# Layer 1 of a deformable-convolution kernel: three taps gathered and six interpolated, with GpSimd's pauses ahead of every second tile

## The chip, the cores and the metric

The kernel runs on all 8 cores of one Trainium2 chip. Each core makes a quarter of the rows of one of the two images of the output. The metric is the time of the slowest core in device microseconds, of which the median of the runs counts.

## What is computed

Two layers, each a normalisation and a deformable convolution, each added to its input. The change touches the second layer alone. For each output pixel and each of nine taps a 3x3 convolution gives an offset and a gate; the normalised image is sampled at that place (bilinear, four corner pixels), multiplied by the gate, and the nine samples of 32 channels are folded by a 32x(32x9) product.

```python
offset = conv2d(x, w_p, b_p, padding=1)             # 2 x 9 offsets a pixel
m = sigmoid(conv2d(x, w_m, b_m, padding=1))         # 9 gates a pixel
p = offset + p_0 + p_n                              # place of pixel, tap
x_off = (g_lt * gather(q_lt_x, q_lt_y) + g_rb * gather(q_rb_x, q_rb_y)
         + g_lb * gather(q_lt_x, q_rb_y) + g_rt * gather(q_rb_x, q_lt_y))
x_off = x_off * m                                   # 9 samples a pixel
out = conv2d(x_off as a (3h, 3w) image, w_conv, stride=3)
x = x + out                                         # the layer's input is added
```

## The kernel before

A core has 1024 pixels in layer 1: `NG1` = 2 groups g of `TT` = 4 tiles t of 128 pixels. "Tile n" below is tile t = n mod 4 of group n // 4.

A sample is made in one of two ways. The first `GT` = 4 taps are *gathered*: the core writes a table of its image to HBM (`table1`, a row holds the four corner pixels of a place, 128 floats), and for each tile and tap GpSimd issues one indirect DMA (`gather`, line 522) that fetches 128 rows by 128 indices into `got1[g][t]`. VectorE multiplies by the corner weights (`weigh_corners`, line 1494), and TensorE adds the four corners by transposing into one PSUM region (line 1073). The other `DT` = 5 taps are *interpolated*: TensorE multiplies columns of the image (`xcol`) with hat weights in x (`chat`), which gives 11 candidate rows a pixel in PSUM (`interpolate`, line 1050); VectorE multiplies these with hat weights in y (`weigh_rows`, line 1368) into `vprod` and `vlast`, adds halves of the rows (lines 1375 and 1378), and TensorE transposes and sums the rest (lines 1063 and 1066). Interpolation takes two taps at a time, a *pair*: the four taps 4 to 7 make two pairs a tile. Tap 8 of an even tile and of the odd tile behind it share a third pair, so even tiles have three pairs and odd ones two (`pairs_of`), 10 a group. `vlast` holds the third pair of both tiles.

Each engine works through its own queue in the order of the program, and waits on semaphores.

- GpSimd (`fetch1`, line 548): for each tile it waits until the four gathers of the tile before have landed (`arrived`), then issues four. Group 1 also waits for its indices.
- VectorE (`apply_weights`, line 1681): for each tile the corner multiply, then `weigh_rows` of the next tile (products of each pair, then the additions); in group 0 one of the `second_places` steps of group 1 stands behind that (indices at t = 0, corner weights at t = 1, row weights at t = 2).
- TensorE, in the loop at the end of `layer1`: for tile n the first pair of tile n+1, a piece of other work (`spread_columns` of the next group in group 0, `convolve_samples` in group 1), the second pair of tile n+1, `turn_samples(n)` (line 1055: waits for the additions of tile n, transposes its products, waits for its corner multiply, transposes that), and then the third pair of tile n+1 if it has one. The interpolation writes two PSUM buffers in turn (`ps_dense`), and so waits for VectorE's reading of the pair but one before.
- ScalarE copies the samples out of PSUM (`copy_samples`, line 681), and makes `chat` (`column_weights`, lines 698 and 700).

Ahead of the loop `spread_columns` (lines 1024 and 1028) and `column_weights` make the hat weights of group 0, among the transposes (line 770) and copies (line 587) of the table's rows; SyncE sends the table once the copies are done, and GpSimd starts when it has landed.

## Time and profile before

| | |
|---|---|
| median of 3 runs | 211.46 us (211.39 to 211.78) |
| the profiled execution | 213.28 us, its span 211.5 us on core 0 (206.5 to 211.5 over the cores) |
| busy share of the span | PE 75%, VectorE 66%, ScalarE 21%, GpSimd 18% |
| from 147 to 203 us | layer 1's tile loop: the gathers are issued |

The shares are means over stages. Layer 0 fills the first 113 us with VectorE and TensorE; the change acts in the last 75 us or so, and there the timeline and the waits of that stretch say more than the shares. A row of the timeline gives the start and the length in us, the engine, the line of the kernel, the operation with what it writes and reads, and in brackets how long the engine stood before it and what released it.

### The profile page before, as it was taken

The page shows a single profiled execution, that of the slowest core. Times are in us where ns is not written, and L with a number is a line of the kernel's source. Part 1 is how long each engine was busy: PE and PEld are TensorE (multiplying, and loading weights), DVE is VectorE, ACT ScalarE, POOL GpSimd, SP SyncE. Part 2 cuts the span into 40 slices and gives each one's busy share as a digit, 9 for nine tenths or more (in the row PEclk, how much of TensorE's full clock was granted, in tenths as well). Part 3 has the DMA queues.
Part 4 walks back from the last instruction along what each step waited for, and adds up shares of the span by engine and source line. Part 5 has one row for each costly group of instructions (what it writes and reads, how often), then busy time and mean ns, then how long its engine had stood idle before and what let it go on. Part 6 is the DMA issues. An engine that isn't in the chain of part 4 may idle for free.

```text
span 211.5 us, 3120 instructions; the slowest of 8 cores (206.5 to 211.5 us)
## 1 busy us (share of the span) xinstructions
PE 158.6 (75%) x1263; PEld 100.2 (47%) x1263; DVE 140.5 (66%) x236; ACT 45.3 (21%) x94; POOL 39.0 (18%) x42
## 2 busy tenths in 40 slices
PE   7157976769999499958996589988478477649742
PEld 2032365547669357758794244863223333324531
DVE  0326999999889967999973652769075666626510
ACT  2004513211153112610213502541204000000100
POOL 2010000300000000000000110002665556556610
PEclk9757699988999979996999956999969976985965
DMA  5999999920000000000000000282101111111100
GB/s 119 258 320 329 331 322 325 337 105 0 0 3 0 0 0 5 4 0 3 0 3 2 0 0 0 62 262 98 50 25 37 37 50 28 37 37 50 43 26 22
DMA packets 7356, 17.60 MB, mean 83 GB/s; under 512 B 962, under 2 KB 3990, under 8 KB 7208
## 3 DMA queue, kind: packets, MB, share of 16 engines
q1 hardware_dynamic: 6024, 14.89, 21.9%
q0 software_dynamic: 1024, 2.10, 3.7%
q10 hardware_dynamic: 288, 0.35, 0.7%
q8 instruction: 12, 0.20, 0.4%
q14 instruction: 8, 0.07, 0.1%
HBM read 15.00 MB, written 2.33 MB: 82 GB/s over the span
## 4 chain that ended last, share of the span: by engine, by line
PE 32%; DVE 26%; DMA 13%; POOL 13%; issue 10%; ACT 2%; SPq 2%; POOLq 1%; DVEq 0%
PE ps_x L923 15%; DVE wprod L1477 12%; POOL got L522 7%; DMA xc<-in_conv_x 6%; POOL win L522 6%; PE ps_pair L887 4%; DMA win<-table,idx 4%; DVE vprod L1452 3%; DMA got<-table,idx 3%; DVE vprod L1457 2%; PE ps_later L786 1%; DMA table<-xc 1%; PE ps_raw L1089 1%; PE ps_raw L1024 1%; DVE stats L1512 1%
## 5 line engine op out<-in xcount | busy, mean ns | idle before, releaser
L923 PE MATMUL ps_x<-early,wprod 128*128 128x128 f32 (+1 forms) x448 | 57.6, 287 | 12.7 <-DVE wprod L1477 12.7
L923 PEld LDWEIGHTS ps_x<-early,wprod 128*128 128x128 f32 (+1 forms) x448 | 51.0, 141 | 22.8 <-issue 11.3
L1477 DVE TENSOR_TENSOR wprod<-win,wwgt 128x1600 f32<-128x1600 f32 x32 | 57.2, 1818 | 0.2
L516 POOL TENSOR_TENSOR aff<-mv,power 128x1 f32<-128x1 f32 x4 | 3.7, 936 | 117.7 <-DVE mv L1220 117.7
L522 POOL DMA_INDIRECT got<-table,idx x16 | 17.2, 1075 | 32.7 <-DMA table<-xc 23.6
L632 ACT ACTIVATE ysumT<-ps_x 128x512 f32<-128x512 f32 x16 | 9.5, 596 | 55.1 <-PE ps_x L923 55.1
L1073 PE MATMUL ps_x<-early,prod 128*128 128x128 f32 x32 | 7.1, 362 | 16.9 <-DVE prod L1494 16.9
L522 POOL DMA_INDIRECT win<-table,idx x16 | 16.7, 1043 | 11.5 <-DMA win<-table,idx 5.5
L887 PE MATMUL ps_pair<-xc,wscaled 128*32 128x512 f32 (+1 forms) x96 | 15.5, 752 | 1.2 <-DMA xc<-in_conv_x 1.2
L1073 PEld LDWEIGHTS ps_x<-early,prod 128*128 128x128 f32 x32 | 4.5, 175 | 18.6 <-DVE prod L1494 18.6
L1050 PE MATMUL ps_later<-win 64*64 64x352 f32 x80 | 11.0, 630 | 1.1 <-DVE vprod L1368 0.5
L1050 PE MATMUL ps_pair<-win 64*64 64x352 f32 x80 | 10.1, 579 | 1.7 <-DVE vprod L1368 0.9
L1494 DVE TENSOR_TENSOR prod<-got,wgt 128x512 f32<-128x512 f32 x4 | 2.8, 692 | 12.1 <-DMA got<-table,idx 12.1
L1494 DVE TENSOR_TENSOR prod<-win,wgt 128x512 f32<-128x512 f32 x4 | 2.8, 693 | 10.4 <-DMA win<-table,idx 10.4
L1512 DVE BATCH_NORM_STATS2 stats<-raw_ahead 128x6 f32<-128x512 f32 x6 | 3.9, 686 | 6.6 <-DMA raw_ahead<-in_x 6.6
L1063 PE MATMUL ps_x<-early,vprod 128*128 128x128 f32 x48 | 7.0, 282 | 1.3 <-issue 0.8
L1063 PEld LDWEIGHTS ps_x<-early,vprod 128*128 128x128 f32 x48 | 5.1, 141 | 5.9 <-issue 4.1
L685 ACT ACTIVATE xc<-ps_x 128x384 f32<-128x384 f32 x4 | 2.0, 491 | 26.0 <-PE ps_x L1073 26.0
L1368 DVE TENSOR_TENSOR vprod<-ps_pair,rhat 128x704 f32<-128x704 f32 x8 | 7.1, 883 | 0.0
L1368 DVE TENSOR_TENSOR vprod<-ps_later,rhat 128x704 f32<-128x704 f32 x8 | 7.1, 883 | 0.0
L1452 DVE TENSOR_TENSOR vprod<-vprod 128x1600 f32<-128x1600 f32 (+1 forms) x4 | 6.9, 1716 | 0.0
L1375 DVE TENSOR_TENSOR vprod<-vprod 128x640 f32<-128x640 f32 x8 | 6.6, 830 | 0.3
(179 smaller groups left out, 191.6 us busy)
## 6 DMA issues: line engine op xcount, KB each, us to landing
win<-in_win_x SPq DMA_DIRECT2D x6, 640.0 KB, 17.6
xc<-in_conv_x SPq DMA_DIRECT2D x1, 2112.0 KB, 19.5
win<-in_win_x SPq DMA_DIRECT2D x6, 320.0 KB, 19.0
table<-xc SPq DMA_DIRECT2D x3, 468.0 KB
xc<-in_conv_x SPq DMA_DIRECT2D x1, 1280.0 KB, 11.7
later<-in_later SPq DMA_DIRECT2D x2, 614.0 KB, 22.7
xc<-in_conv_x SPq DMA_DIRECT2D x1, 768.0 KB, 15.2
table<-xc SPq DMA_DIRECT2D x1, 702.0 KB
```

The source lines that it names most:

```text
L522: pool.indirect_dma_start(into[t][:, s * P:(s + 1) * P], None, tab, bass.IndirectOffsetOnAxis(ap=idx[:, slot, k:k + 1], axis=0),).then_inc ...
L632: nc.scalar.activation(ysumT[:, c % SUMS, :], sum_bank[c % 2], ACT.Copy).then_inc(ysumT_copied, 1)
L887: last = nc.tensor.matmul(conv_bank[m][32 * j:32 * (j + 1), i0 * P:i1 * P], wscaled[0:P, b, dy, :], rows, start=(dy == 0), stop=(dy == 2))
L923: last = nc.tensor.matmul(sum_bank[c % 2][0:m, t * P:(t + 1) * P], wprod[r % WPRODS][:, at + a:at + a + m], idn[:], start=(q == 0), stop=( ...
L1050: nc.tensor.matmul(ps_dense[n % 2][W * r:W * (r + 1), h * GPIX:h * GPIX + WROWS * C], chat[g % 2][W * h:W * (h + 1), pair, slot * P + W * ...
L1063: nc.tensor.matmul(bank[:, P:2 * P], vprod[:, t % 2, r, :], idn[:], start=(r == 0), stop=(r == HALF - 1), is_transpose=True)
L1073: last = nc.tensor.matmul(bank[:, 0:P], prod[:, t % 2, q * P:(q + 1) * P], idn[:], start=(q == 0), stop=(q == CORNERS - 1), is_transpose=True)
L1368: nc.vector.tensor_tensor(dst, ps_dense[pair_number(0, t, pair) % 2][:].rearrange("p (d n) -> p d n", d=2)[:, :, 0:WROWS * C].rearrange("p ...
L1375: nc.vector.tensor_tensor(vprod[:, t % 2, 0:half, :], vprod[:, t % 2, 0:half, :], vprod[:, t % 2, HALF:WROWS, :], ALU.add).then_inc(v_adde ...
L1452: made["hats"] = mark(nc.vector.tensor_tensor(square, side[:, N:2 * N, :].unsqueeze(3).broadcast_to([P, N, SIDE, SIDE]), side[:, 0:N, :].u ...
L1477: nc.vector.tensor_tensor(wprod[r % WPRODS].rearrange("p (k n c) -> p k n c", k=PAIR, c=C), taps, wwgt[:, m % 2, w:w + PAIR * WIN].rearran ...
L1512: return nc.vector.bn_stats(stats[:, h, :], raw[:, b, h * GPIX:(h + 1) * GPIX])
```

## The change

`GT` goes from 4 to 3: three taps are gathered, six interpolated. So there are 24 gathers in place of 32, each tile has three pairs of its own (12 a group, not 10), and the sharing of a third pair between two tiles goes, with the functions that counted it. `vlast` has a place for each of two tiles and two taps, and is summed in the same manner as `vprod`: added in halves, then three transposes. The spread of the third pair covers 512 columns. The first block of the samples has 96 rows, the third block tap 7 and 8 (`wd2`). The buffers of layer 0 keep their size by a name of their own (`S0` = 4). GpSimd waits for the tile before only at even t, so six gathers are issued between two such waits.

```diff
-GT = 4
+GT = 3
+S0 = 4
 DT = 9 - GT
 BLOCKS1 = 3
-PAIRS = 10
-SPREADS = 3
+PAIRS_A_TILE = DT // 2
+PAIRS = TT * PAIRS_A_TILE
+SPREADS = PAIRS_A_TILE
...
-        vlast = sb("vlast", [P, 2, WROWS, C])
+        vlast = sb("vlast", [P, 2, WROWS, 2 * C])
...
-        def pairs_of(t):
-            return range(3 if t % 2 == 0 else 2)
         def pair_number(g, t, pair):
-            return g * PAIRS + sum(len(pairs_of(k)) for k in range(t)) + pair
-        def pairs_done(g, t):
-            return pair_number(g, t, len(pairs_of(t)))
+            return g * PAIRS + t * PAIRS_A_TILE + pair
         def additions_done(g, t):
-            return 6 * g + sum(2 - k % 2 for k in range(t + 1))
+            return 2 * (g * TT + t + 1)
...
-                        if t or g:
+                        if (t or g) and t % 2 == 0:
...
-                    N = GPIX if k < 2 else GPIX // 2
-                    nc.scalar.activation(chat[u][:, k, 0:N], ps_raw[:, 0:N], ACT.Abs).then_inc(chat_abs, 1)
+                    nc.scalar.activation(chat[u][:, k, :], ps_raw, ACT.Abs).then_inc(chat_abs, 1)
                     act.wait_ge(chat_abs, SPREADS * g + k + 1)
-                    nc.scalar.activation(chat[u][:, k, 0:N], chat[u][:, k, 0:N], ACT.Relu, bias=1.0,
...
-                    if k < 2:
-                        last = nc.tensor.matmul(ps_raw[:, :], spr[:, k, :], conv_out[g % 2][:], start=True, stop=True)
-                    else:
-                        for h in range(2):
-                            last = nc.tensor.matmul(
-                                ps_raw[W * h:W * (h + 1), 0:2 * P], spr[:, k, W * h:W * (h + 1)],
-                                conv_out[g % 2][:].rearrange("p (a t n) -> p a t n", t=2, n=P)[:, :, h, :],
-                                start=True, stop=True)
+                    last = nc.tensor.matmul(ps_raw[:, :], spr[:, k, :], conv_out[g % 2][:], start=True, stop=True)
...
-                            at, tap, slot = (t + h, 8, t // 2) if pair == 2 else (t, GT + 2 * pair + h, t)
-                            top = QROWS + g * GROWS + 2 * at + r + tap // 3 - 1 - REACH1
+                            tap = GT + 2 * pair + h
+                            top = QROWS + g * GROWS + 2 * t + r + tap // 3 - 1 - REACH1
                             nc.tensor.matmul(ps_dense[n % 2][W * r:W * (r + 1), h * GPIX:h * GPIX + WROWS * C],
-                                             chat[g % 2][W * h:W * (h + 1), pair, slot * P + W * r:slot * P + W * (r + 1)],
+                                             chat[g % 2][W * h:W * (h + 1), pair, t * P + W * r:t * P + W * (r + 1)],
                                              xcol[W * h:W * (h + 1), top * C:(top + WROWS) * C],
...
-                    for a in range(0, KEPT, CORNERS):
+                    for r in range(0, HALF, 2):
                         last = nc.tensor.matmul(bank[:, 2 * P:3 * P],
-                                                vlast[:, t % 2, a:a + CORNERS, :].rearrange("p w c -> p (w c)"), idn[:],
-                                                start=(a == 0),
-                                                stop=(a + CORNERS == KEPT), is_transpose=True)
+                                                vlast[:, t % 2, r:r + 2, :].rearrange("p w n -> p (w n)"), idn[:],
+                                                start=(r == 0), stop=(r == HALF - 2), is_transpose=True)
                     last.then_inc(v_turned, 1)
                     pe.wait_ge(used, tile + TT + 1)
                     for q in range(CORNERS):
-                        last = nc.tensor.matmul(bank[:, 0:P], prod[:, t % 2, q * P:(q + 1) * P], idn[:], start=(q == 0),
+                        last = nc.tensor.matmul(bank[0:GT * C, 0:P], prod[:, t % 2, q * GT * C:(q + 1) * GT * C], idn[:], start=(q == 0),
...
-                            if s < 2:
+                            if s == 0:
+                                w, m = wdsb[0][0:GT * C, :], samples[g % 2][0:GT * C, s, a:z]
+                            elif s < BLOCKS1:
...
-                        after = pairs_of(t + 1) if tile + 1 < NG1 * TT else range(0)
+                        after = range(PAIRS_A_TILE) if tile + 1 < NG1 * TT else range(0)
...
-                for pair in pairs_of(t):
-                    if not (first and t < 2):
-                        if pair == 0:
-                            dve.wait_ge(v_turned, tile - 1)
-                        elif pair == 2:
-                            dve.wait_ge(v_turned, tile)
+                if not (first and t < 2):
+                    dve.wait_ge(v_turned, tile - 1)
+                for pair in range(PAIRS_A_TILE):
                     n = pair_number(g, t, pair)
                     dve.wait_ge(v_mm, 4 * n + 4)
                     if pair < 2:
                         dst = vprod[:, t % 2].rearrange("p w (d c) -> p d w c", c=C)[:, 2 * pair:2 * pair + 2]
-                        hats_of = rhat[:, u, t * DT + 2 * pair:t * DT + 2 * pair + 2, :]
                     else:
-                        dst, hats_of = vlast[:], rhat[:, u, t * DT + 4:(t + 1) * DT + 5:DT, :]
+                        dst = vlast[:, t % 2].rearrange("p w (d c) -> p d w c", c=C)
+                    hats_of = rhat[:, u, t * DT + 2 * pair:t * DT + 2 * pair + 2, :]
                     nc.vector.tensor_tensor(
                         dst,
-                        ps_dense[pair_number(0, t, pair) % 2][:].rearrange("p (d n) -> p d n", d=2)[
+                        ps_dense[n % 2][:].rearrange("p (d n) -> p d n", d=2)[
                             :, :, 0:WROWS * C].rearrange("p d (w c) -> p d w c", c=C),
                         hats_of.unsqueeze(3).broadcast_to([P, 2, WROWS, C]), ALU.mult).then_inc(v_read, 1)
-                dve.wait_ge(v_read, pairs_done(g, t))
+                dve.wait_ge(v_read, pair_number(g, t, PAIRS_A_TILE))
                 half = WROWS - HALF
-                nc.vector.tensor_tensor(vprod[:, t % 2, 0:half, :], vprod[:, t % 2, 0:half, :],
-                                        vprod[:, t % 2, HALF:WROWS, :], ALU.add).then_inc(v_added, 1)
-                if t % 2 == 0:
-                    nc.vector.tensor_tensor(vlast[:, :, 0:WROWS - KEPT, :], vlast[:, :, 0:WROWS - KEPT, :],
-                                            vlast[:, :, KEPT:WROWS, :], ALU.add).then_inc(v_added, 1)
+                for rows in (vprod, vlast):
+                    nc.vector.tensor_tensor(rows[:, t % 2, 0:half, :], rows[:, t % 2, 0:half, :],
+                                            rows[:, t % 2, HALF:WROWS, :], ALU.add).then_inc(v_added, 1)
...
-                    prod[:, t % 2, :].rearrange("p (k s c) -> p s k c", k=CORNERS, c=C),
+                    prod[:, t % 2, 0:GT * P].rearrange("p (k s c) -> p s k c", k=CORNERS, c=C),
...
-            tap, q = min(GT + 2 * k + h, 8), slice(W * h, W * (h + 1))
+            tap, q = GT + 2 * k + h, slice(W * h, W * (h + 1))
...
+    wd2 = np.concatenate([w4[0:C, 7], w4[0:C, 8]] * 2, 0)
```

## Rows read from the trace of the kernel before

**Rows 1.** Cores of the profiled execution: span, mean granted TensorE clock.

```profile
core 0: 211.5 us, clock 0.858
```

**Rows 2.** Line 522, the gathers: duration min/median/max in ns; idle before; who waited.

```profile
L522 POOL DMA_INDIRECT win<-table,idx x16: 942/947/1348, 175.6 to 200.5; - x16
...
  issue: 7.3, 24
...
  DVE prod L1494: 22.5, 8
```

**Rows 3.** Timeline of GpSimd: start us, us, engine, line, operation [idle before <-releaser].

```profile
146.95 1.49 POOL L522 DMA_INDIRECT got<-table,idx  x1 [23.60 <-DMA table<-xc]
...
154.03 1.35 POOL L522 DMA_INDIRECT got<-table,idx  x1 [1.83 <-DMA got<-table,idx]
...
185.08 1.30 POOL L522 DMA_INDIRECT win<-table,idx  x1 [0.31 <-issue]
...
200.51 0.95 POOL L522 DMA_INDIRECT win<-table,idx  x1 [0.30 <-issue]
```

**Rows 4.** Timeline, tile 0's corner multiply, then tile 1's with tile 2's third pair.

```profile
153.87 0.69 DVE L1494 TENSOR_TENSOR prod<-got,wgt 128x512 f32<-128x512 f32 x1 [5.44 <-DMA got<-table,idx]
...
160.64 0.69 DVE L1494 TENSOR_TENSOR prod<-got,wgt 128x512 f32<-128x512 f32 x1 [2.55 <-DMA got<-table,idx]
...
161.39 0.66 PE L1073 MATMUL ps_x<-early,prod 128*128 128x128 f32 x4 [0.32 <-DVE prod L1494]
...
162.19 0.82 PE L1050 MATMUL ps_later<-win 64*64 64x352 f32 x8
...
163.22 0.89 DVE L1368 TENSOR_TENSOR vlast<-ps_later,rhat 128x704 f32<-128x704 f32 x1 [0.29 <-PE ps_later L1050]
...
164.15 0.83 DVE L1375 TENSOR_TENSOR vprod<-vprod 128x640 f32<-128x640 f32 x1
...
164.89 0.35 DVE L1378 TENSOR_TENSOR vlast<-vlast 128x192 f32<-128x192 f32 x1
```

**Rows 5.** Timeline, the end: tile 7's corner multiply, the last convolution, its copy.

```profile
203.07 0.69 DVE L1494 TENSOR_TENSOR prod<-win,wgt 128x512 f32<-128x512 f32 x1 [3.73 <-DMA win<-table,idx]
...
204.86 1.50 PE L1089 MATMUL ps_raw<-xc,later 128*32 128x128 f32 x8
...
207.67 0.28 ACT L692 ACTIVATE ysumT<-ps_raw 128x128 f32<-128x128 f32 x1 [2.21 <-PE ps_raw L1089]
```

**Rows 6.** Timeline ahead of the gathers: the column weights of group 0.

```profile
135.16 1.02 PE L1024 MATMUL ps_raw<-conv_out,later 128*128 128x512 f32 x2
...
136.22 0.60 ACT L698 ACTIVATE win<-ps_raw 128x512 f32<-128x512 f32 x1 [0.73 <-PE ps_raw L1024]
...
137.74 0.60 PE L1028 MATMUL ps_raw<-conv_out,later 128*64 128x256 f32 x4
...
138.38 0.39 ACT L698 ACTIVATE win<-ps_raw 128x256 f32<-128x256 f32 x1 [0.30 <-PE ps_raw L1028]
...
139.98 0.60 ACT L587 ACTIVATE xc<-ps_pair 128x512 f32<-128x512 f32 x1 [0.28 <-PE ps_pair L770]
```

**Rows 7.** Busy time by stretch: length, engines' busy us, granted clock, DMA share, GB/s.

```profile
156.92:158.10 1.18, 1.18 (x2) 0.38 (x2) 1.03 (x6) 0.00 (x0) 0.94 (x1) 0.50 0.21 56
165.15:166.06 0.91, 0.76 (x7) 0.76 (x8) 0.80 (x5) 0.00 (x0) 0.91 (x1) 1.00 0.26 72
170.83:172.61 1.78, 1.78 (x17) 0.70 (x10) 1.64 (x6) 0.00 (x0) 1.46 (x2) 0.65 0.23 58
```

**Rows 8.** Timeline of TensorE: the eight transposes of products, and the next.

```profile
196.06 0.87 PE L1063 MATMUL ps_x<-early,vprod 128*128 128x128 f32 x6
...
196.99 0.60 PE L1073 MATMUL ps_x<-early,prod 128*128 128x128 f32 x4
```

**Rows 9.** Timeline of VectorE: the third pair after a wait; an addition.

```profile
178.44 0.89 DVE L1368 TENSOR_TENSOR vlast<-ps_pair,rhat 128x704 f32<-128x704 f32 x1 [1.17 <-PE ps_pair L1050]
...
184.74 0.82 DVE L1375 TENSOR_TENSOR vprod<-vprod 128x640 f32<-128x640 f32 x1
```

More of the change, by code:

```diff
@@ L66 @@
 HALF = (WROWS + 1) // 2
-KEPT = 2 * CORNERS
 CHUNKS0 = GPIX // P
@@ L98 @@
 MIDDLE = dict(fold_proj=P, rooms=2 * 2 * MOST, lows=2 * 2 * MOST)
-LATER = dict(conv_w1=4 * 32, above=P, grid0=12, conv_fold=27, rows=NG * TT, rows1=NG1 * TT, sel=SLOTS * C, grid1=27, grid2=27, w4=9 * C, steps1=WROWS, frame=REGION * WP, spread=SPREADS * P, wd0=C, wd=C,
+LATER = dict(conv_w1=4 * 32, above=P, grid0=12, conv_fold=27, rows=NG * TT, rows1=NG1 * TT, sel=SLOTS * C, grid1=27, grid2=27, w4=9 * C, steps1=WROWS, frame=REGION * WP, spread=SPREADS * P, wd0=C, wd=C, wd2=C,
              gamma=1, beta=1, bias1=1, inner=1)
@@ L151, in build @@
         w4sb = later_of["w4"].rearrange("p (s n) -> p s n", s=9)
-        wdsb = [later_of["wd0"], later_of["wd"]]
+        wdsb = [later_of["wd0"], later_of["wd"], later_of["wd2"]]
         gam = later_of["gamma"]
@@ L201, in build @@
         rdist = sb("rdist", [P, TT * DT, WROWS])
-        got_all = sb("got", [P, TT, GT * P])
+        got_all = sb("got", [P, TT, S0 * P])
         got = [got_all[:, t, :] for t in range(TT)]
         vprod = sb("vprod", [P, 2, WROWS, 4 * C])
-        vlast = sb("vlast", [P, 2, WROWS, C])
+        vlast = sb("vlast", [P, 2, WROWS, 2 * C])
         v_flat = vprod[:].rearrange("p k w n -> p (k w n)")
@@ L216, in build @@
         wwgt = sb("wwgt", [P, 2, MOST * WIN])
-        prod = sb("prod", [P, 2, GT * P])
+        prod = sb("prod", [P, 2, S0 * P])
         columns_of = win_all[:, 0:TT * 9 * P + SPREADS * GPIX]
@@ L237, in build @@
         xcol = columns_of[:, 0:XROWS * C]
-        got1 = [got, [columns_of[:, XROWS * C + t * GT * P:XROWS * C + (t + 1) * GT * P] for t in range(TT)]]
+        got1 = [[got_all[:, t, 0:GT * P] for t in range(TT)], [columns_of[:, XROWS * C + t * GT * P:XROWS * C + (t + 1) * GT * P] for t in range(TT)]]
         fin = ysumT[:, 0:NG1, 0:P]
@@ L1807, in _lay_out @@
                  grid1=grid1, grid2=grid2, rows=rows, rows1=rows1, sel=sel, rooms=rooms, lows=rooms - (H - 1), steps=np.broadcast_to(steps, (P, SIDE)), steps1=steps1, frame=frame,
-                 spread=spread, conv_fold=conv_fold, w4=w4, wd0=wd0, wd=wd,
+                 spread=spread, conv_fold=conv_fold, w4=w4, wd0=wd0, wd=wd, wd2=wd2,
                  gamma=around(f["L0_conv_bn_gamma"]), beta=around(f["L0_conv_bn_beta"]),
```

3 lines of the change are left out of this document (1 added, 2 removed).

## Prediction, made before the changed kernel was run

> **What bounds the kernel now.** I read the spans of the cores first [rows 1]: core 0 is the slowest with 211.5 us. Then the chain of waits: from 147 us to the end it runs through GpSimd's row gathers, their landings and, at the very end, one multiply, one set of transposes, one convolution and the store. The view of line 522 says how this stage is built [rows 2]: 32 gathers (two groups of 16, one of them shown) with a median of 0.947 us, and 0.30 us of issue between two of a run (7.3 us over 24); VectorE's corner multiply `weigh_corners` waited 22.5 us for them in all. The timeline gives the cadence [rows 3]: the first gather at 146.95, the next tile's first at 154.03 after a pause of 1.83 us for the landing of the tile before, the last at 200.51. There are seven such pauses. The corner multiply of tile 0 starts at 153.87, that of tile 7 at 203.07 [rows 4, 5]: 7.0 us per tile, which is 4 x 1.25 us and a pause. In that time VectorE and TensorE do a piece of about 4.6 us [rows 4] and then stand. So gathers bound the stage, and the store hangs on the last one [rows 5].
>
> **The gather chain after the change.** 24 gathers instead of 32, and pauses ahead of tiles 2, 4 and 6 alone: 3 instead of 7. In a run, one gather costs 0.947 + 0.30 = 1.25 us [rows 2]. The last gather's descriptors are done at 201.46 and its multiply starts at 203.07 [rows 3, 5]: 1.6 us to land. The first gather after a pause took 1.35 us [rows 3], 0.4 more than the median. Six in a row then last 6 x 1.25 - 0.3 + 0.4 = 7.6 us, and with 1.6 us of landing and 0.25 us to restart a run of two tiles takes 9.45 us; tile 4 waits some 0.4 us more, as GpSimd reads its new indices there. The start moves: to 147.51, see the next part. The first gather took 1.49 us there [rows 3]; so tile 0 lands at 147.51 + 0.5 + 3 x 1.25 - 0.3 + 1.6 = 153.1, tile 1 at 156.8, tile 3 at 166.2, tile 5 at 176.1, tile 7 at 185.6. If nothing else held it, the last multiply would come 17 us earlier. It will not, because the work taken from GpSimd goes to the two engines that stood.
>
> **Ahead of the gathers.** `spread_columns` for k = 2 becomes one 512-column product in place of two half ones: 1.02 us for 0.60 us on TensorE [rows 6]. `column_weights` runs 512 columns in place of 256: 0.60 for 0.39 us in the first pass [rows 6], and the same +0.21 in the second. ScalarE does this just before the last two copies into the table rows, the second of which starts at 139.98 and releases the table's last transfers. TensorE's 0.42 us moves the three row transposes behind it, ScalarE's path is the longer one: 0.42 + 0.21 + 0.21 less the 0.28 us for which it stood ahead of that copy [rows 6], +0.56 us, all of it on GpSimd's start. Bounds: 0 if a gap that I do not see takes it up, 0.84 if none does. The added 32 columns of `later` (16 KB) land in the loading stage, some 60 us before layer 1 reads them: nothing. Tap 8's own weight block `wd2`, the 96-row operand in the first product, the other PSUM bank numbering and the smaller index arrays add no instruction.
>
> **The tile loop after the change.** Every tile has three interpolated pairs now, not three and two in turn, and adds `vlast` over 320 elements each time, not 192 every second time. The corner multiply shrinks from 512 to 384 elements: by the 704-element product (0.89 us) and the 192-element addition (0.35 us) [rows 4] an element costs 1.04 ns, so 0.56 for 0.69 us, and the 320-element addition 0.48 us. VectorE's work per tile goes from 3.9 us (mean of an odd and an even tile) to 0.56 + 3 x 0.885 + 0.82 + 0.48 = 4.5 us. The order matters more than that sum. In TensorE's queue the third pair of tile n+1 stands behind `turn_samples(n)`, which waits for the corner multiply of tile n; behind it wait the next tile's first pairs, and VectorE waits for the third pair before it can add. Before, that held for every second tile; now for all. One such pass at full clock is in the trace [rows 4]: corner multiply at 160.64, its transposes at 161.39 (0.66 us), interpolation at 162.19 (0.82 us), third product at 163.22, additions 164.15 and 164.89 to 165.24. From multiply to the end of the additions: 4.60 us. With 0.13 us less in the multiply and 0.13 more in the last addition it stays 4.60.
>
> In group 0 VectorE has more to do after the additions: index arithmetic 1.18 us, corner weights 0.91, row weights 1.78 [rows 7]; the last grows with 264 for 220 elements by 4 x 0.045 = 0.18. TensorE's nine transposes of the products fall beside these. In group 1 they don't: eight take 0.93 us up to the next start [rows 8], nine 1.06, and they begin when the additions end, so the corner transposes come 0.06 + 1.06 - 0.56 - 0.05 = 0.5 us later than the multiply would allow; a pass takes 5.1 us. `top_offset` fits into the wait for the third pair.
>
> The sum: multiply of tile 0 at 153.1; tile 1 at +4.6 + 1.18 = 158.9; tile 2 at +4.6 + 0.91 = 164.4; tile 3 at +4.6 + 1.96 = 171.0; tile 4 at +4.6 = 175.6; tiles 5, 6, 7 at +5.1 each = 180.7, 185.8, 190.9. All landings above lie ahead of these (tile 7 by 5 us), so gathers no longer decide after tile 0, and VectorE with TensorE do. TensorE's granted clock: after the wait ahead of 153.87 (5.44 us on VectorE, somewhat less on TensorE) [rows 4] the stretch from 156.92 had 0.50, half clock or 1.2 GHz of 2.4 [rows 7]; after a later wait the third product stood 1.17 us for TensorE against 0.29 at full clock [rows 4, 9]. The wait ahead of tile 0 stays, at about 4.6 us. I charge one such spell at the start, +1.0 us (0.88 and some of the transposes); bounds 0 and 2. Later gaps are about 1 us. The last multiply comes at 191.9.
>
> The end: 8.43 us from the last multiply to 211.5 now [rows 1, 5]; the last convolution and its copy took from 204.86 to 207.95, at half clock. It may gain up to 1.4 us if the clock stays up; I take 0.7. Span 191.9 + 8.4 - 0.7 = 199.6 us, 11.9 less than 211.5. The profiled execution itself took 213.28 us, 1.8 more than the median of the runs, 211.46; I take the 11.9 us off the median: **199.6 us**.
>
> **A rule against the change.** A gather that starts while VectorE adds two SBUF operands takes longer: the one at 185.08, inside the addition of 184.74 to 185.56, took 1.30 us, 0.35 over the median [rows 3, 9]; and the one at 154.03, with 0.4 us more, starts inside the corner multiply of 153.87, also of two SBUF operands [rows 3, 4]. The Trainium skill ("SBUF — State Buffer", section "Who interferes with whom") says that a VectorE instruction with two SBUF inputs and a GpSimd instruction that reads SBUF exclude each other, and that the later one waits for the whole of the first; the trace agrees, with 0.35 and 0.40 us. It is rival 1.
>
> **Rivals.**
> 1. *Gathers stay the bound through these collisions.* VectorE now does such additions and multiplies 1.9 us of each 5. If each of the 24 gathers paid 0.38 us (four are charged already), 7.6 us are added, tile 7 lands at 193.2 instead of 185.6, 1.3 us behind my last multiply: 200.9. With 0.55 each (the first gather's excess) 204.9. For: the two rows. Against: the median of all is 0.947, so most meet nothing [rows 2]. It decides from 0.26 us per gather.
> 2. *TensorE at half clock in more passes.* A pass holds about 4 us of TensorE work (three interpolations, nine and four transposes), so at half clock it is near 7 to 7.5 us and TensorE-bound. Two to three such passes cost 4 to 6 us: 204 to 206. For: the granted clock of core 0 is 0.858 now [rows 1]. Against: its falls follow waits for gathers, which go.
> 3. *The other side:* half clock all through. Seven passes of 7, three spreads of 1.9 and the convolutions make 57.4 us, the last multiply at 210.5 and the end at 219. It gets slower than before once the last multiply is later than 203.07, that is from about 60% of the stage at half clock.
> 4. *The change does not do what it says:* GpSimd stalls inside a run of six, as if each tile still paused. A tile is then 3 x 1.25 - 0.3 + 0.4 + 1.6 + 0.25 = 5.7 us, tile 7 lands at 193.4: 201.1. For: no run of more than four is in the trace. Against: a gather lands 1.6 us after its descriptors and the next takes 1.25, so two or three are under way at any time, in six no more than in four.
>
> **How the numbers follow.** Forecast (197.2 to 201) 0.62; rival 1 0.10; rival 2 0.17; rival 3 0.04; rival 4 0.07. The low end is my sum without the half-clock spell (1.0), with the whole gain at the end (0.7) and without the later start (0.6): 197.2. The high end takes in rivals 1 and 4 and the lower part of rival 2: 204.5. Outside lie about 0.15. A change of 0.2% is what a measurement of this kernel can tell from none; only rival 3 is slower than that: slower 0.04, same 0.01, faster 0.95.
>
> **What would show it.** 24 gathers with three pauses, the last landing by 186 to 188; VectorE's wait for gathers down from 22.5 to about 6 us, nearly all ahead of tile 0; corner multiplies of group 1 some 5.1 us apart; VectorE waiting about 0.5 us ahead of each third product, for TensorE. If instead the corner multiplies wait for landings, rival 1 or 4 holds (long gathers, or long gaps between them); if they are 7 us apart at a granted clock of 0.5, rival 2 or 3. I am wrong in the main point if TensorE's queue hides the third pair, so that VectorE runs without waits: then passes are 4.5 us and the end is near 197.

## The result, and the profile after

| | kernel before | changed kernel |
|---|---|---|
| median of the runs side by side, us | 211.62 (211.39 to 211.79) | 202.34 (199.71 to 207.38) |
| ratio, 95% interval | | 0.949 (0.945 to 0.953) |
| profiled execution: time, span, us | 213.28, 211.5 | 199.71, 197.8 |

The ratio leaves out executions in which the cores of one die run over 1% longer at a lower clock; here that longer die is itself the effect that is explained below, so several kernels below have a median and no ratio. The two medians alone give 0.956.

The forecast was 199.6 us with a range of 197.2 to 204.5. The total lies in it, though past 201, where the forecast's own band ended, and it did not come about as forecast. The first view to read is that of the cores, since the kernel before showed no such split. Core, span, mean granted TensorE clock, changed kernel:

```profile
core 0: 197.8 us, clock 0.914
core 1: 196.9 us, clock 0.927
...
core 3: 197.8 us, clock 0.927
core 4: 191.9 us, clock 0.938
...
die 0 (median of its cores): 197.4 us, clock 0.927
die 1 (median of its cores): 191.7 us, clock 0.937
```

The cores of one die need 6 us more for the same program. What is the same on both is what the change did to the gathers. The view of their line on core 3, the page's core, which answers to [rows 2] (duration min/median/max in ns, first and last start; who waited):

```profile
L515 POOL DMA_INDIRECT got<-table,idx x12: 940/944/1186, 140.7 to 156.2; - x12
L515 POOL DMA_INDIRECT win<-table,idx x12: 942/946/1504, 159.4 to 175.3; - x12
...
  DVE prod L1472: 2.8, 1
```

There are 24 instead of 32, each as long as before. `weigh_corners` waits for them once, 2.8 us ahead of tile 0, where it waited 22.5 us before. The gathers are off the path; 1.3 us in all went to gathers longer than the median (24.0 us busy on the page, less 24 x 0.945).

What takes their place is seen on a core of the quiet die. Core 4, timeline: corner multiplies of tiles 0, 6 and 7 with the pass between them (start, duration, idle before and releaser), then the last copy; it answers to [rows 4, 5]:

```profile
148.26 0.56 DVE L1472 TENSOR_TENSOR prod<-got,wgt 128x384 f32<-128x384 f32 x1 [2.56 <-DMA got<-table,idx]
...
179.80 0.55 DVE L1472 TENSOR_TENSOR prod<-win,wgt 128x384 f32<-128x384 f32 x1
180.27 0.88 DVE L1348 TENSOR_TENSOR vprod<-ps_later,rhat 128x704 f32<-128x704 f32 x1
181.07 0.88 DVE L1348 TENSOR_TENSOR vprod<-ps_pair,rhat 128x704 f32<-128x704 f32 x1
182.49 0.89 DVE L1348 TENSOR_TENSOR vlast<-ps_later,rhat 128x704 f32<-128x704 f32 x1 [0.54 <-PE ps_later L1034]
183.42 0.82 DVE L1356 TENSOR_TENSOR vprod<-vprod 128x640 f32<-128x640 f32 x1
184.16 0.48 DVE L1356 TENSOR_TENSOR vlast<-vlast 128x320 f32<-128x320 f32 x1
184.56 0.55 DVE L1472 TENSOR_TENSOR prod<-win,wgt 128x384 f32<-128x384 f32 x1
...
188.02 0.28 ACT L685 ACTIVATE ysumT<-ps_raw 128x128 f32<-128x128 f32 x1 [1.15 <-PE ps_raw L1072]
```

Tile 7 comes 4.76 us behind tile 6, where it was 6.9 us before. Between the two VectorE stands only for the 0.54 us ahead of the third product, which the prediction named. All four cores of that die step like this (5.4, 5.8, 6.3, 4.5, 4.9, 4.7, 4.8 us on core 4).

On core 3 the same seven steps hold waits of a kind that no core of the kernel before shows. Timeline of core 3 around the longest, TensorE, VectorE, ScalarE and GpSimd:

```profile
173.50 0.82 PE L1034 MATMUL ps_later<-win 64*64 64x352 f32 x8
...
178.95 1.24 PE L1034 MATMUL ps_later<-win 64*64 64x352 f32 x8 [2.15 <-DVE vlast L1348]
...
178.01 0.89 DVE L1348 TENSOR_TENSOR vlast<-ps_later,rhat 128x704 f32<-128x704 f32 x1 [3.77 <-remote]
...
176.42 0.49 ACT L678 ACTIVATE xc<-ps_x 128x384 f32<-128x384 f32 x1 [7.39 <-remote]
...
175.30 0.94 POOL L515 DMA_INDIRECT win<-table,idx  x1 [0.27 <-issue]
```

The interpolation of the third pair ended at 174.32 by its record; VectorE's product of it starts at 178.01, 3.7 us later, where the lag is 0.14 or 0.15 us on cores 4 to 7. The releaser reads "remote", that is, none of the core's own records explains the time. ScalarE's copy of the corner transposes (ended at 173.47) starts 2.95 us late in the same way. VectorE goes on about when the last gather of the run of six has landed (175.30 + 0.94, and the 1.6 us read in the prediction, make 177.8), ScalarE 1.6 us earlier. Such a wait, for a TensorE result that by its record is there already, is called a stall below. Core 3 has two more, with waits of 1.41 and 2.58 us in tiles 1 and 2; cores 0 to 2 have three each, of 0.3 to 3.8 us, cores 4 to 7 none, and the kernel before none on any core (its lags are 0.14 to 0.22 us wherever VectorE waited). The trace also has the time of each increment of a semaphore: TensorE's eight for this pair and the next, whose records end at 174.32 and 175.12, come together, from 177.86 to 178.16. After this stall, in which TensorE stood 2.15 us ahead of 178.95, it runs slower for a while, at a granted clock of 0.56 for 1.00 before (0.50 would be 1.2 GHz of 2.4): the windows view of core 3 (length, busy us of PE, PEld, DVE, ACT, POOL, granted clock, DMA share, GB/s):

```profile
172.00:175.00 3.00, 2.97 (x29) 1.64 (x28) 2.21 (x5) 0.00 (x0) 2.46 (x3) 1.00 0.22 60
...
180.00:183.00 3.00, 2.98 (x21) 2.57 (x18) 2.23 (x4) 0.00 (x0) 0.00 (x0) 0.56 0.00 0
```

### The profile page after: what moved, and what is told of

Its sections match the earlier page's. It is cut to its first block, busy times and chain, and to the rows that moved or that the text cites. A ratio compares the mean times of both kernels' runs of the same rounds, so it can differ in the third digit from the quotient of the medians.

```text
span 197.8 us, 3189 instructions; the slowest of 8 cores (190.7 to 197.8 us)
## 1 busy us (share of the span) xinstructions
PE 152.5 (77%) x1299; PEld 97.0 (49%) x1299; DVE 144.3 (73%) x244; ACT 46.0 (23%) x94; POOL 29.1 (15%) x34
## 3 DMA queue, kind: packets, MB, share of 16 engines
q0 software_dynamic: 768, 1.57, 2.9%
## 4 chain that ended last, share of the span: by engine, by line
DVE 44%; PE 38%; issue 6%; DMA 4%; another core or an unknown queue 3%; ACT 2%; POOL 1%; DVEq 0%; SPq 0%; POOLq 0%
PE ps_x L915 15%; DVE wprod L1455 13%; PE ps_pair L879 4%; DMA raw_ahead<-in_x 4%; DVE vprod L1348 3%; DVE vprod L1430 3%; DVE vlast L1348 3%; PE ps_pair L1034 2%; DVE vprod L1435 2%; PE ps_later L1034 2%; DVE vprod L1356 2%; PE ps_later L778 2%; PE ps_x L1047 2%; DVE stats L1490 2%
## 5 line engine op out<-in xcount | busy, mean ns | idle before, releaser
L915 PE MATMUL ps_x<-early,wprod 128*128 128x128 f32 (+1 forms) x448 | 54.7, 277 | 15.7 <-DVE wprod L1455 15.5
L915 PEld LDWEIGHTS ps_x<-early,wprod 128*128 128x128 f32 (+1 forms) x448 | 48.2, 136 | 25.5 <-issue 12.5
L515 POOL DMA_INDIRECT got<-table,idx x12 | 11.8, 983 | 24.1 <-DMA table<-xc 19.4
L879 PE MATMUL ps_pair<-xc,wscaled 128*32 128x512 f32 (+1 forms) x96 | 14.2, 694 | 0.7 <-DMA xc<-in_conv_x 0.7
L515 POOL DMA_INDIRECT win<-table,idx x12 | 12.2, 1016 | 7.0 <-issue 5.0
L1047 PE MATMUL ps_x<-early,vprod 128*128 128x128 f32 x48 | 8.2, 317 | 2.7 <-DVE vlast L1356 1.4
L1348 DVE TENSOR_TENSOR vlast<-ps_later,rhat 128x704 f32<-128x704 f32 x4 | 3.6, 891 | 6.6 <-remote 3.8
L1034 PEld LDWEIGHTS ps_pair<-win 64*64 64x64 f32 x96 | 2.7, 137 | 11.1 <-DVE vlast L1348 4.4
L1015 PE MATMUL ps_raw<-conv_out,later 128*128 128x512 f32 x12 | 7.6, 719 | 0.0
L1348 DVE TENSOR_TENSOR vlast<-ps_pair,rhat 128x704 f32<-128x704 f32 x4 | 3.6, 891 | 4.7 <-remote 2.6
```

What stands on the lines that cost most here:

```text
L515: pool.indirect_dma_start(into[t][:, s * P:(s + 1) * P], None, tab, bass.IndirectOffsetOnAxis(ap=idx[:, slot, k:k + 1], axis=0),).then_inc ...
L879: last = nc.tensor.matmul(conv_bank[m][32 * j:32 * (j + 1), i0 * P:i1 * P], wscaled[0:P, b, dy, :], rows, start=(dy == 0), stop=(dy == 2))
L915: last = nc.tensor.matmul(sum_bank[c % 2][0:m, t * P:(t + 1) * P], wprod[r % WPRODS][:, at + a:at + a + m], idn[:], start=(q == 0), stop=( ...
L1015: last = nc.tensor.matmul(ps_raw[:, :], spr[:, k, :], conv_out[g % 2][:], start=True, stop=True)
L1034: nc.tensor.matmul(ps_dense[n % 2][W * r:W * (r + 1), h * GPIX:h * GPIX + WROWS * C], chat[g % 2][W * h:W * (h + 1), pair, t * P + W * r:t ...
L1047: nc.tensor.matmul(bank[:, P:2 * P], vprod[:, t % 2, r, :], idn[:], start=(r == 0), stop=(r == HALF - 1), is_transpose=True)
```

## Experiments

**Pauses ahead of every tile.** The three taps stay, the order of the pauses is that of before.

```diff
-                        if (t or g) and t % 2 == 0:
+                        if t or g:
```

> The changed kernel with the pause put back ahead of every tile: three gathers in a row, seven pauses. Theory (with both parts of the change the loop of VectorE and TensorE sets the end, and gathers have some 5 us of slack): a tile of gathers is then 3 x 1.25 - 0.3 + 0.4 + 1.6 + 0.25 = 5.7 us against passes of 4.8 to 5.1, so gathers decide again, corner multiplies are 5.7 us apart, and the time is 2 to 4 us over that of the changed kernel: 203 to 204.5. If pauses had no part in the gain (three taps alone do it), 200.6 as the changed kernel.

Measured: 197.56 us (196.98 to 198.65), ratio 0.937 (0.932 to 0.941): faster than the change as it stands, whose interval lies wholly above (0.945 to 0.953), though the gathers do decide again. Core 4, corner multiplies of tiles 4 to 7:

```profile
171.15 0.55 DVE L1472 TENSOR_TENSOR prod<-win,wgt 128x384 f32<-128x384 f32 x1
176.60 0.56 DVE L1472 TENSOR_TENSOR prod<-win,wgt 128x384 f32<-128x384 f32 x1 [0.54 <-DMA win<-table,idx]
182.54 0.56 DVE L1472 TENSOR_TENSOR prod<-win,wgt 128x384 f32<-128x384 f32 x1 [1.40 <-DMA win<-table,idx]
188.25 0.56 DVE L1472 TENSOR_TENSOR prod<-win,wgt 128x384 f32<-128x384 f32 x1 [1.18 <-DMA win<-table,idx]
```

The steps of 5.5 to 5.9 us are the expected 5.7, waits for landings included. What the expectation missed is that this kernel has next to no stall (lags of 0.14 or 0.15 us, three on core 5 of 0.54 to 0.63; spans 191.0 to 195.2 us). Where nothing stalls the pauses do cost the lower part of the 2 to 4 us expected: from tile 0 to tile 7 cores 0 to 3 need 38.1 to 38.7 us here, the quiet cores of the change 36.2 or 36.3. So the gain comes from the three taps; leaving out every second pause saves 2 us on one die and costs more on the other.

**The pauses alone.** The kernel before, four taps, with eight gathers in a row.

```diff
-                        if t or g:
+                        if (t or g) and t % 2 == 0:
```

> The kernel before, four gathered taps, with the pause only ahead of every second tile: eight gathers in a row. Theory (gathers bound the kernel before): a run of two tiles takes 8 x 1.25 - 0.3 + 0.4 + 1.6 + 0.25 = 11.95 us instead of 14, tile 7 lands 41.3 us after tile 0 instead of 49.2, so 7.9 us less: 203.5. GpSimd stays the bound, VectorE waits at each second tile. If a row of more than four gathers stalls, nothing or little is gained: 209 to 211.5.

Measured: 214.61 us (212.4 to 216.18) against 211.19. Where nothing stalls the expected gain is there: cores 0 to 4 and 6 have spans of 194.8 to 202.6 us. But cores 5 and 7 are the two longest in every execution, and they alone stall in the profiled one. Core 5:

```profile
161.10 0.89 DVE L1368 TENSOR_TENSOR vlast<-ps_later,rhat 128x704 f32<-128x704 f32 x1 [5.93 <-remote]
...
188.53 0.89 DVE L1368 TENSOR_TENSOR vlast<-ps_pair,rhat 128x704 f32<-128x704 f32 x1 [7.37 <-remote]
```

The stalls are not a matter of three taps, and with eight in a row they are longer than with six.

**No pause at all.** The change without its landing waits: 24 gathers, only the indices of group 1 are waited for.

```diff
-                        if (t or g) and t % 2 == 0:
-                            pool.wait_ge(arrived[1 + g][t - 1] if t else arrived[g][TT - 1], 16 * GT)
```

> The changed kernel with no wait for landings on GpSimd at all: 24 gathers in a row, group 1 waiting for its indices alone. Theory (gathers have slack): the last landing comes some 6 us earlier and the time stays within 1 us of the changed kernel, 199.6 to 201.6. Rival (gathers, with their collisions with VectorE, still decide): 4 to 6 us less, 195 to 197.

Measured: 216.65 us (215.39 to 217.56). Both expectations fell. Cores 0 to 3 have spans of 189.9 to 193.4 us and the steps of the quiet cores above, so there the landings have slack, as forecast; cores 4 to 7 need 209.3 to 214.6. Core 4, VectorE's waits for the first two pairs of tile 2, the interpolation that the second is for, a wait of ScalarE, and the last gather:

```profile
161.66 0.89 DVE L1346 TENSOR_TENSOR vprod<-ps_pair,rhat 128x704 f32<-128x704 f32 x1 [4.29 <-remote]
176.28 0.89 DVE L1346 TENSOR_TENSOR vprod<-ps_later,rhat 128x704 f32<-128x704 f32 x1 [13.72 <-remote]
...
154.76 0.82 PE L1032 MATMUL ps_later<-win 64*64 64x352 f32 x8 [1.57 <-DVE vlast L1346]
...
164.39 0.60 ACT L688 ACTIVATE win<-ps_raw 128x512 f32<-128x512 f32 x1 [12.95 <-remote]
...
172.91 0.94 POOL L515 DMA_INDIRECT win<-table,idx  x1 [0.30 <-issue]
```

An interpolation recorded at 154.76 reaches VectorE at 176.28, 0.8 us after the last gather has landed (172.91 + 0.94 + 1.6 = 175.45). While gathers come without a break, results trickle; when they end, the stall ends, and the steps from tile 4 on (4.8 us) are those of a quiet core. The packets of instruction fetches do not explain it: on this core none moves between 146 and 185 us.

The times of the semaphore increments show what trickles. TensorE signals an interpolation by four increments, 0.04 us apart on a quiet core. Here the four for the product of 161.66 come at 155.19, 157.30, 159.43 and 161.57, that for ScalarE's copy of 164.39 at 164.36, and those for the product of 176.28 at 167.16, 170.65, 174.15 and 176.25; from 177.66 to 177.99 seven more follow, 0.04 to 0.10 us apart. In between TensorE begins later matmuls, the next interpolation at 169.19 among them, and the increments of VectorE and ScalarE that the trace has come 0.01 or 0.02 us after their instructions end. So TensorE's signals wait, in their order, while TensorE works on. The gathers' data are not late: on all eight cores the last DMA packet of a gather ends 1.2 us (median) after the gather's record.

**The third pair ahead of the corner transposes.** The change, with the transposes of the gathered corners taken out of `turn_samples` and put behind the third pair of the next tile.

```diff
+                def turn_gathers(tile):
+                    t = tile % TT
+                    bank = ps_x[t % 2]
...
+                        turn_gathers(tile)
```

> The changed kernel with the transposes of the corner multiply moved behind the third pair in TensorE's queue (the transposes of the products stay ahead of it). Theory (VectorE waits about 0.5 us a tile for the third pair, because it stands behind the corner multiply's transposes): 0.3 to 0.5 us a tile less, 2.5 to 4 us in all, 197 to 198. Rival (VectorE's own work fills the pass, or TensorE's total work does): within 0.5 us of the changed kernel.

Measured: 203.78 us (199.83 to 205.72). On the quiet die (cores 0 to 3 here, 190.0 to 192.1 us) the last two steps are 4.5 us instead of 4.7 and 4.8, and VectorE's wait ahead of the third product falls from 0.54 to 0.3 us. So the order matters, at 0.2 us a tile for the 0.3 to 0.5 expected, but from tile 0 to tile 7 that die still needs 35.9 to 37.0 us; cores 4 to 7 stall up to 4 us.

**The change once more**, to see whether the stalls come again.

> The changed kernel itself once more, unaltered, as the ground for the three beside it. If TensorE's late results belong to the order of the gathers, they come again on one die, 1 to 4 us each, and the time is again 199.5 to 205. If they were an accident of one run, the corner multiplies come at the steps of the calm die (5.4, 5.8, 6.3, 4.5, 4.9, 4.7, 4.8 us) on all cores and the time is 193.5 to 196.

Measured: 203.44 us (203.18 to 203.86). They do, in each of its four executions, now on cores 4 to 7 (spans 193.1 to 201.4 us, cores 0 to 3 190.3 to 193.4). Which die is hit is thus not fixed by the kernel. Core 5:

```profile
160.10 0.89 DVE L1348 TENSOR_TENSOR vlast<-ps_pair,rhat 128x704 f32<-128x704 f32 x1 [4.09 <-remote]
```

**Six in a row, with a longer rest behind each pause.** Six memsets of 256 columns of a spare tile follow each landing wait.

```diff
                             pool.wait_ge(arrived[1 + g][t - 1] if t else arrived[g][TT - 1], 16 * GT)
+                            for _ in range(6):
+                                rest(256)
```

> The change with its six gathers in a row, but GpSimd fills some 2.1 us more with memsets of a tile that nobody reads behind each pause, so that six gathers take about 11.4 us, as 2 x 5.7 us in the run with a pause ahead of every tile. Number in a row: six still stand in a row without a pause, so TensorE's results are late on one die again, and the time is 199 to 203 (about 196 from where the last gathers land, and 3 to 6 us of stalls). Gathers per microsecond: they are as few as with a pause ahead of every tile, which showed no stall, so none is seen and the time is 195.5 to 197.5, set by the landings of tiles 6 and 7 at about 182.6 and 187.1 us.

Measured: 204.03 us (202.25 to 206.28). The rest came as planned and changed nothing of the stalls. Core 5, the last rest, the last gather, the stall:

```profile
173.72 2.15 POOL L517 MEMSET pace<- 128x256 f32 x6 [1.70 <-DMA win<-table,idx]
...
182.41 0.94 POOL L525 DMA_INDIRECT win<-table,idx  x1 [0.27 <-issue]
...
185.25 0.89 DVE L1361 TENSOR_TENSOR vlast<-ps_pair,rhat 128x704 f32<-128x704 f32 x1 [3.73 <-remote]
```

The mean over a long stretch is not what counts: six back to back do it, with 2.1 us more between two runs as without.

**Evenly spaced, a start every 1.46 us.** No landing wait; a memset of 128 columns stands ahead of every gather.

```diff
+                    if rests:
+                        rest(rests)
                     pool.indirect_dma_start(into[t][:, s * P:(s + 1) * P], None, tab,
```

> The change with no landing wait at all, but a memset of 128 columns ahead of every gather, so that one gather starts every 1.5 to 1.6 us: 24 in a row, with as many gathers in a microsecond as in the change (six in 9.2 to 9.7 us). Number in a row without a landing wait: as with no pause, stalls of 10 us and more on one die, 212 to 217. Gathers per microsecond: as the change, stalls of 1 to 4 us, 199 to 205. If it is the gathers issued back to back, 0.30 us apart, that hurt, none is late: the last gather starts at about 179 and lands at about 182, ahead of the corner multiply of tile 7 at 184.6, VectorE decides on every core, and the time is 193.5 to 196.

Measured: 210.2 us (208.85 to 211.74); cores 0 to 3 at 193.8 to 194.6 us, core 5 at 209.9. Its first and last gather (23 steps in 33.6 us) and two stalls:

```profile
143.69 1.13 POOL L527 DMA_INDIRECT got<-table,idx  x1 [0.57 <-POOL pace L517]
...
177.33 0.95 POOL L527 DMA_INDIRECT win<-table,idx  x1 [0.27 <-issue]
...
164.19 0.89 DVE L1359 TENSOR_TENSOR vlast<-ps_pair,rhat 128x704 f32<-128x704 f32 x1 [7.20 <-remote]
...
179.94 0.89 DVE L1359 TENSOR_TENSOR vlast<-ps_later,rhat 128x704 f32<-128x704 f32 x1 [6.64 <-remote]
```

Between the expectations: with a start every 1.21 to 1.25 us the longest wait was 15.8 us and four cores were past 209 us, here it is 7.2 us and one core; with six in a row it is 4.2.

**Evenly spaced, a start every 1.95 us**, as many in a microsecond as with a pause ahead of every tile; still no landing wait.

```diff
+                        rest(rests)
...
+                        gather(table1, GT, g, t, arrived[1 + g][t], got1[g], rests=256)
```

> The even pace once more, still without any landing wait (24 gathers in a row), but with two memsets of 256 columns ahead of every gather, so that one starts every 1.9 to 1.95 us, as many in a microsecond as with a pause ahead of every tile (three in 5.7 us). If only a wait for a landing, with no gather under way, undoes what a run of gathers builds up, stalls of several microseconds stay, as at 1.46 us (waits of 7 us): 203 to 212. If it is enough that the gathers come no denser, none of TensorE's results is late, the last gather starts near 188 and lands near 190.5, the corner multiply of tile 7 stands there instead of at 184.6, and the time is 197.5 to 200, set by the gathers.

Measured: 201.17 us (200.9 to 201.59), ratio 0.954 (0.949 to 0.960). No stall on any core. Core 3, first and last gather (23 steps in 44.95 us), then what VectorE's products of line 1360 waited for:

```profile
143.96 1.13 POOL L528 DMA_INDIRECT got<-table,idx  x1 [0.30 <-POOL pace L517]
...
188.91 0.95 POOL L528 DMA_INDIRECT win<-table,idx  x1 [0.27 <-POOL pace L517]
...
  PE ps_pair L1046: 1.7, 4
  PE ps_later L1046: 1.6, 4
```

So no wait for a landing is needed: 24 in a row do no harm if they come slowly enough. The gathers are then the bound, at 5.6 to 6.1 us a tile of group 1; the time is 1.2 us past the upper end of the expected one, as tile 0's multiply also comes later: 6.7 us behind the first gather (150.70 on core 3), where it was 5.4.

**Half the bytes.** As without pauses, but each gather brings 256 bytes to a partition and leaves the second half of each gathered row out.

```diff
-                    pool.indirect_dma_start(into[t][:, s * P:(s + 1) * P], None, tab,
+                    pool.indirect_dma_start(into[t][:, s * P:s * P + into_w], None, tab if into_w == P else tab.rearrange("n (h c) -> (n h) c", h=2),
```

> No landing wait at all, as in the run without pauses (216.65), but each gather brings 256 bytes to a partition in place of 512, so half of every gathered row is left out; as many gathers and rows, half the bytes. If the bytes under way make TensorE's results late, the stalls of 14 to 25 us shrink to those of six in a row or less: 194 to 203. If it is the number of gathers or of rows, they stay: 212 to 217.

Measured: 216.92 us (215.9 to 218.63), as with whole rows (216.65); cores 0 to 3 are hit, up to 214.0 us. Core 3, the longest stall, and its queue (packets, MB, share; 768 packets and 1.57 MB with whole rows):

```profile
176.72 0.89 DVE L1348 TENSOR_TENSOR vprod<-ps_later,rhat 128x704 f32<-128x704 f32 x1 [17.19 <-remote]
...
q0 software_dynamic: 768, 0.79, 1.7%
```

It is the gathers, their packets or the signals of their landings that count, not their bytes.

**Three, four and five in a row**, all with the third pair first. In the second and third a landing is waited for after every fourth or fifth gather, whichever tile it belongs to.

```diff
-                        if (t or g) and t % 2 == 0:
+                        if t or g:
```

```diff
+                    if run:
+                        if sent and len(sent) % run == 0:
+                            pool.wait_ge(*sent[-1])
+                        sent.append((done, 16 * (s + 1)))
```

> Two edits together: a pause ahead of every tile (three gathers in a row) and the third pair ahead of the transposes of the gathered corners. Without stalls the third pair first takes 0.3 us off each tile of group 1, as on the calm die of its own run, but with a pause ahead of every tile the gathers decide group 1 at 5.5 to 5.7 us a tile, and hide it: 196.5 to 198, as with the pauses alone. If VectorE's passes decide after all, 195 to 196. No late results of TensorE on any core, since there are only three in a row.

> Three taps and the third pair ahead of the corner transposes, with GpSimd waiting for the last landing after every fourth gather, whichever tile it belongs to: 24 gathers in six runs of four, as long in a row as in the kernel before. Number in a row, harmless up to four: no late results of TensorE. A run takes 6.9 us, so that the last gather starts near 181.6 and lands near 184.2, a microsecond behind the calm corner multiply of tile 7 at about 183.4: 194.5 to 196.5, faster than with three in a row (197.8). If the three taps' denser work makes four too many, stalls as with six, 198 to 202.

> As the run with four, but GpSimd waits after every fifth gather. The last gather lands near 182.2, ahead of the corner multiply, so without stalls VectorE decides on every core: 193.5 to 195.5. If lateness grows steadily from four in a row to six (1 to 4 us a stall there), stalls of 0.5 to 2 us come on one die: 196 to 200.

Measured: three 197.79 us (197.17 to 198.55), ratio 0.933 (0.928 to 0.938); four 197.41 (196.57 to 198.58), 0.933 (0.926 to 0.939); five 198.25 (197.94 to 200.32), 0.937 (0.932 to 0.943). None can be told from the first experiment. With four, the quiet core 4 shows the pass that was aimed at, 4.5 us without a wait worth the name:

```profile
179.01 0.55 DVE L1483 TENSOR_TENSOR prod<-win,wgt 128x384 f32<-128x384 f32 x1
181.47 0.89 DVE L1359 TENSOR_TENSOR vlast<-ps_later,rhat 128x704 f32<-128x704 f32 x1 [0.31 <-PE ps_later L1039]
183.54 0.55 DVE L1483 TENSOR_TENSOR prod<-win,wgt 128x384 f32<-128x384 f32 x1
```

Its span is 190.8 us. The slowest, core 0 with 195.0, started its gathers 2.3 us later (144.7 against 142.4) and waited 1.9 us in tile 2 for an interpolation that was late by its own record; cores 1 and 3 have stalls of 1.4 and 1.5 us. With three in a row two cores have one, of 1.2 and 1.6 us. With five, cores 0 to 3 each have one, the longest of each 1.9 to 2.7 us. By the number of gathers in a row, 1.21 to 1.25 us apart, the longest single stall is 1.6 us (three), 1.5 (four), 2.7 (five), 4.2 (six, in four runs), 7.4 (eight), 15.8 (no wait at all).

## Why the prediction came out, and where it failed

**The gather chain: right.** One landing wait is left, of 2.8 us (forecast 4.6), and tile 7's last gather had its descriptors done at 178.92 on core 4, so it landed near 180.5, 4 us ahead of its multiply (forecast 5). From one run of six to the next it is 9.2 to 9.7 us there, forecast 9.45.

**Ahead of the gathers: not seen at the end that counts.** The longer third spread was charged 0.56 us on GpSimd's start. From the first spread product to the first gather it is 16.05 us before and 16.02 after on core 4: something took it up, and 0 was the lower bound.

**The loop: right in its mechanism, 0.35 us per tile too long.** VectorE decides, and the third product waits for a pair that stands behind the corner transposes: 0.52 and 0.54 us on core 4 for the forecast 0.5. The pass was put at 5.1 us and is 4.7 to 4.9. The step that failed is 4.60 + 0.5. In the pass of [rows 4] the third interpolation began 0.80 us behind the corner transposes (161.39 to 162.19), and not because of them: it waited for VectorE to have read the first pair out of the PSUM buffer that it writes. Core 0 before, the weights of that interpolation:

```profile
162.19 0.21 PEld L1050 LDWEIGHTS ps_later<-win 64*64 64x64 f32 x8 [0.38 <-DVE vprod L1368]
```

Core 4 after, where that product (180.27, 0.88 us) is over, corner transposes and third interpolation:

```profile
181.00 0.60 PE L1056 MATMUL ps_x<-early,prod 128*96 128x128 f32 x4
...
181.53 0.82 PE L1034 MATMUL ps_later<-win 64*64 64x352 f32 x8
```

Here it is 0.53 us. So the 0.5 us was added to a start that another wait had set, 0.27 us too much, and the 4.60 us ran to the end of the last addition, 0.08 us past the start of what follows: 5.1 - 0.35 = 4.75. The experiment with the third pair first confirms the order as the cause. The spell at half clock (1.0 us) was not there on core 4: from 148 to 154 us, behind the first landing, the granted clock was 1.00. From tile 0 to tile 7 a quiet core needs 36.3 us for the forecast 38.8.

**The end: 1.1 us gained for 0.7.** From the last multiply of core 4 to its end it is 7.3 us, 8.43 before [rows 1, 5].

**What failed: "in six no more than in four".** Against rival 4 the prediction argued that two or three gathers are under way at any time, in a run of six no more than in a run of four, so that a longer run changes nothing. For GpSimd that is right, and rival 4 did not happen: its gathers keep their 1.21 to 1.25 us through all 24. For the rest of the core it is wrong. With six in a row TensorE's signals come late on the cores of one die, and core 3 needs 44.6 us from tile 0 to tile 7 (146.1 to 190.7) where a quiet core needs 36.3.

That the total came out is luck: the two misses, the pass and the stalls, cancel with a third, the start. The sum for the span was 147.5 to the first gather, 5.6 to the first multiply, 38.8 of loop and 7.7 of end; core 3 shows 140.7, 5.4, 44.6 and 7.1. The start was taken from core 0 of the execution before, which began its gathers 3.3 to 5.1 us later than cores 4 to 7; core 3 after the change starts them 4.4 us ahead of core 0, and ends with it, as it stalls more. By estimate, a kernel as calm on all cores as cores 4 to 7 takes about 194 us (192.1 and the 1.9 between span and time), below the low end of the range.

**Rivals.** Rival 1 (collisions) is real and small: the gather at 175.13 on core 4, beside the corner multiply of 175.06, took 1.30 us, but all such excess on core 3 is 1.3 us, not 7.6. (Its threshold of 0.26 us spreads 6.3 us over all 24 gathers; over the 20 not charged yet it is 0.32.) Rivals 2 and 3 (half clock): the slow stretches that there are follow stalls, as in the window from 180 us above. The other side of the bet, slower than before, would have come by a mechanism that was not on the list: without any pause the kernel takes 216.65 us.

The Trainium skill ("SBUF — State Buffer", section "Who interferes with whom") says that DMA never contends with a compute engine and that TensorE and ScalarE never wait on anyone. Read as a rule for whole kernels, the runs differ: with gathers every 1.21 to 1.25 us the signal of a TensorE result reached VectorE 20.7 us after the end of its record (155.58 to 176.28 in the run without pauses), and with one every 1.95 us none did. Whether the SBUF ports of which that section speaks have a part in it, no run here shows.

**What stays open.** Shown is what the stalls depend on: on gathers in a row and on their spacing, not on bytes, taps, or a landing wait as such; and that it is TensorE's semaphore increments that come late. A backlog that grows while gathers start faster than one in some time between 1.46 and 1.95 us, and drains in a pause, fits all the runs. What holds the increments back is not shown, nor, as the ends of matmul records are modelled, whether TensorE's results themselves are late.

The two dies differ in one more thing. A gather's landing makes 16 increments, 384 for 24 gathers. In every run with three taps the trace has 364 to 384 of them on each core of the quiet die, and on each core of the other 198 to 274 with three in a row or one every 1.95 us, 161 to 202 with four or five, 81 to 171 with six, 128 to 172 with one every 1.46 us, 53 to 98 with no pause at all, half rows included. The kernel before, which does not stall, has this split too: 237 to 293 of 512 on cores 0 to 3, 494 to 510 on cores 4 to 7. So the split is there without stalls, and in every run that stalls it is the die with the missing records that does. Which die that is stays the same over the runs of a chip: cores 4 to 7 on chips 6 and 1, 0 to 3 on chip 10. Increments that come late and records that are missing may have one cause, and that may lie in the recording of the trace: each execution of the changed kernel and of the experiments that stands here has the recorded spans of its cores, so no run shows whether the stalls are there without recording.

## To carry to other kernels

A wait that only costs time on its own engine can be what keeps other engines on time: before a pause between gathers goes, look at how many then run back to back, and after it is gone, look at all cores for results that are consumed microseconds after the record of their producer has ended. A stall that shows on one die alone may belong to how that die is recorded; this case leaves it open. Take apart a change that has two halves: here three taps alone with the old pauses give 197.56 us, the pauses alone with four taps 214.61, and both together 202.34. When a pass is read off the trace and a delay is added to a start in it, first see what set that start.

## What the runs showed of the hardware that was not expected

- TensorE's semaphore increments reached VectorE and ScalarE late while GpSimd issued gathers back to back, on one die of the chip: by 3.7 us on the changed kernel's core 3, by 20.7 us without pauses, one by one, 2.1 to 3.5 us apart; not with 1.95 us between two starts.
- From the first gather on that die's traces lack a part of the semaphore increments, in the kernel before too (237 to 293 of 512 landing increments, for 494 to 510 on the other).
- Halving the bytes of each gather (0.79 for 1.57 MB) left the time where it was, 216.92 for 216.65 us.
- GpSimd issues a little faster on odd cores: inside a run gathers start every 1.21 or 1.22 us there and every 1.25 us on even ones (medians), in every kernel without memsets between them, the one before among them (gaps of 0.27 and 0.30 us). On the changed kernel the two odd cores of the hit die have the longest waits, 3.77 and 3.80 us.
